# v of the last two steps ahead of their gates, and gate turns between convolution halves

## The edit

The ten bands of the last two steps are put in one list of events: bands 3 and 4 of steps 3 and 4 first, then bands 0 to 2 of step 3, then of step 4. All v turns from tile 8 on stand in the loop's round of step 3; the gates of tiles 12 to 18 come in the last round and behind it. The turns of tiles 15 to 18 stand between halves of the first two convolution blocks; two matmuls ahead of the convolution (`warm_up(WARM_MOVE, ...)`) are gone. On VectorE a tile's maxima now come ahead of the sums of the tile before it. The gates of tiles 12 to 18 are written and read in three lots by SP (before: four tiles by GpSimd's queue, three by SP's); the write and read of tiles 8 and 9 now stand behind the v transfers. Four memsets of `vTB` move from VectorE to GpSimd. Cut to its core:

```diff
-        V_AT = {(LAST, 0): STEPS[-2][:2], (LAST, 1): STEPS[-2][2:] + STEPS[-1]}
+        EVENTS = ([(g, c) for g in range(LAST - 1) for c in range(len(ZCH))]
+                  + [(g, c) for g in (LAST - 1, LAST) for c in (3, 4)] + [(g, c) for g in (LAST - 1, LAST) for c in range(3)])
+        GATES_AT = {(g + 1, c): [STEPS[g][k] for k in ks] for g in range(LAST - 1) for c, ks in ((1, [0]), (2, [1]), (3, [2, 3]))}
+        GATES_AT.update({(LAST, 2): [12], (LAST, 3): [13], (LAST, 4): [14]})
+        GATES_AT.update({(LAST + 1, c): [15 + c] for c in range(4)})
+        V_AT = {at_: ts for at_, ts in GATES_AT.items() if at_[0] < LAST - 1}
+        V_AT.update({(LAST - 1, c): [8 + 2 * c, 9 + 2 * c] for c in range(4)})
+        V_AT[LAST - 1, 4] = STEPS[LAST]
...
-        Y_BANKS = [0, 1, 4, 5, 7, 2, 3, 6]
+        Y_BANKS = [1, 2, 5, 4, 0, 7, 3, 6]
...
+            sp.wait_ge(vtok_ready, TILES)
+            to_memory(sp, v_rows, DVE_SCALES, 2, 0, v_written[2])
+            to_memory(sp, v_rows, TILES - 1, 1, 0, v_written[2])
+            sp.wait_ge(v_written[1], 16)
+            from_memory(sp, v_rows, image[1], 2 * PAIR_IMAGES, 0, v_in)
+            write_pair(sp, SPLIT // 2 - 1)
+            sp.wait_ge(v_written[2], 16 * 2)
+            from_memory(sp, v_rows, image[3], IMAGES - image[3], 0, v_in)
             read_pair(sp, SPLIT // 2 - 1)
...
-                    for t in back(g - 1, c - 1):
-                        inverse_sums(t)
...
+                    for t in GATES_AT.get((g, c), []):
+                        maxima(t)
                     if g >= LAST:
+                        for t in SUMS_AT.get((g, c), []):
+                            inverse_sums(t)
...
-            for k in range(2):
-                nc.vector.memset(vTB[k][64:128, :], 0.0).then_inc(wout_ready, 1)
...
-            dve.wait_ge(pool_in, 16 * GROUPS)
-            dve.wait_ge(g_in, 16 * GROUPS)
+            dve.wait_ge(g_in, 16 * GROUPS * 3)
...
-            warm_up(WARM_MOVE, rewarm)
-            pe.wait_ge(pairs_in, PAIRS_IN)
-            pe.wait_ge(v_in, 16 * GROUPS * 3)
+            node_sums()
+
+            BETWEEN = {(0, 0): [15], (0, 4): [16], (1, 0): [17], (1, 4): [18]}
...
-                    if n == 4:
+                    if n in (2, 3, 4):
+                        pe.wait_ge(zc_ready, len(EVENTS) - 4 + n - 1)
+                    if n == 5:
                         pe.wait_ge(w_added, 2)
...
                     for j in range(BLK):
+                        for t in BETWEEN.get((n, j), []):
+                            turn_gates(t)
+                        if n == 0 and j == 0:
+                            pe.wait_ge(vtok_ready, TILES)
+                            pe.wait_ge(pairs_in, PAIRS_IN)
+                            pe.wait_ge(v_in, 16 * GROUPS * V_READS)
```

More of the change, by code:

```diff
@@ L202, in build @@
         rewarm = wproj_sb[:, :, :].rearrange("p a b -> p (a b)")[:, 0:512]
-        WARM_START, WARM_MOVE = 2, 1
+        WARM_START = 2
         EARLY = 6
@@ L243, in build @@
         v_written = [sem(f"v_written{k}") for k in range(3)]
-        g_written = [sem(f"g_written{k}") for k in range(3)]
+        g_written = [sem(f"g_written{k}") for k in range(4)]
         v_in, g_in = sem("v_in"), sem("g_in")
-        pool_in = sem("pool_in")
         g_mid = sem("g_mid")
+        vTB_ready = sem("vTB_ready")
         part_gated, part_added = sem("part_gated"), sem("part_added")
@@ L284, in build @@
         stored = sem("stored")
-        BACK = {1: [0], 2: [1], 3: [2, 3]}
         BLOCKS_AT = {(0, 3): [0], (0, 4): [1], (1, 0): [2], (1, 1): [3], (1, 4): [4, 5], (2, 0): [6], (2, 1): [7], (2, 4): [8]}
         LAST = len(STEPS) - 1
-        V_AT = {(LAST, 0): STEPS[-2][:2], (LAST, 1): STEPS[-2][2:] + STEPS[-1]}
-        def back(g, c):
-            return [STEPS[g][k] for k in BACK.get(c, []) if 0 <= g and k < len(STEPS[g])]
+        EVENTS = ([(g, c) for g in range(LAST - 1) for c in range(len(ZCH))]
[6 more added lines that the diff above has]
+        V_AT[LAST - 1, 4] = STEPS[LAST]
+        EXPS_AT = {at_: ts for at_, ts in GATES_AT.items() if at_[0] < LAST - 1}
+        EXPS_AT.update({(LAST - 1, c + 1): GATES_AT[LAST - 1, c] for c in (1, 2, 3)})
+        EXPS_AT.update({(LAST, 3): [12], (LAST, 4): [13], (LAST + 1, 0): [14, 15], (LAST + 1, 1): [16], (LAST + 1, 2): [17], (LAST + 1, 3): [18]})
+        SUMS_AT = {(g, c + 1): ts for (g, c), ts in GATES_AT.items() if g < LAST}
+        SUMS_AT.update({(LAST, 3): [12], (LAST, 4): [13], (LAST + 1, 0): [14], (LAST + 1, 1): [15], (LAST + 1, 2): [16],
+                        (LAST + 1, 3): [17], (LAST + 1, 4): [18]})
         def at(g, k):
@@ L299, in pairs_of, with event @@
             return list(range(STEPS[g][0] // 2, STEPS[g][-1] // 2 + 1))
-        def order(g, k):
-            return (k + 3) % len(ZCH) if g == LAST else k
+        def event(g, c):
+            return EVENTS[len(ZCH) * g + c]
+        GATES_IN = [max(n for n, (s, ch) in enumerate(EVENTS) if s == g and ch <= 2) + 1 for g in range(LAST + 1)]
+        V_IN = [max(n for n, (s, ch) in enumerate(EVENTS) if s == g and ch >= 3) + 1 for g in range(LAST + 1)]
         def projected(ch):
@@ L319, in ahead, with turned_at, normalised_at @@
             return list(range(n if n == first else n + 1, min(n + 2, end)))
-        def turned_in(g, c):
-            return pairs_of(g)[c - 2:c - 1] if g < len(STEPS) and c >= 2 else []
+        def turned_at(g, c):
+            if g >= LAST - 1:
+                return pairs_of(LAST) if (g, c) == (LAST - 1, 0) else []
+            return pairs_of(g + 1)[c - 2:c - 1] if c >= 2 else []
+        def normalised_at(g, c):
+            if (g, c) == (LAST - 2, 4):
+                return STEPS[LAST]
+            return at(g + 1, 2 * c - 2) + at(g + 1, 2 * c - 1) if c and g < LAST - 1 else []
         PAIRS = [ts[k:k + 2] for ts in STEPS for k in range(0, len(ts), 2)]
@@ L328, in build @@
                  for s in range(0, IMAGES, 2 * PAIR_IMAGES) for a, b in ((0, 8), (8, 14)) if s + a < IMAGES]
-        def v_at(g, c):
-            return V_AT.get((g, c), []) if g >= LAST else back(g - 1, c)
         def staged(t, n=1):
-            if t == TILES - 1:
-                return spare[:, BATCH:BATCH + 1]
-            return (spare if t // BATCH == LAST - 1 else stage)[0:ROWS, t % BATCH:t % BATCH + n]
+            if t >= SPARE:
+                m = (0, 1, 2, 3, 0, 1, 4)[t - SPARE]
+                return (spare_w if DVE_SCALES <= t < DVE_SCALES + 2 else spare)[:, m:m + n]
+            return stage[0:ROWS, t % BATCH:t % BATCH + n]
         def v_words(t):
@@ L499, in _ @@
                 sp.dma_start(dst, src).then_inc(w_late, 16)
-            for p in range(SPLIT // 2):
+            for p in range(SPLIT // 2 - 1):
                 write_pair(sp, p)
@@ L517, in _ @@
[L517 to L525, removed]
@@ L526, in _ @@
-            sp.wait_ge(v_written[1], 16 * 2)
-            from_memory(sp, v_rows, image, IMAGES - image, 0, v_in)
-            sp.wait_ge(g_written[2], 16)
[L529 to L534, removed]
+            image = [t // 2 * PAIR_IMAGES for t in (SPLIT, SPARE, SPARE + 2, DVE_SCALES)] + [IMAGES]
@@ new lines, in _ @@
+            sp.wait_ge(vtok_ready, SPARE)
+            to_memory(sp, v_rows, SPLIT, 2, 0, v_written[0])
+            sp.wait_ge(vtok_ready, DVE_SCALES)
+            to_memory(sp, v_rows, SPARE, BATCH, 0, v_written[1])
+            sp.wait_ge(v_written[0], 16)
+            from_memory(sp, v_rows, image[0], PAIR_IMAGES, 0, v_in)
+            sp.wait_ge(vtok_ready, TILES)
+            to_memory(sp, v_rows, DVE_SCALES, 2, 0, v_written[2])
+            to_memory(sp, v_rows, TILES - 1, 1, 0, v_written[2])
@@ new lines, in _ @@
+            sp.wait_ge(v_written[1], 16)
[3 more added lines that the diff above has]
+            from_memory(sp, v_rows, image[3], IMAGES - image[3], 0, v_in)
+            read_pair(sp, SPLIT // 2 - 1)
+            sp.wait_ge(gate_ready, SPARE)
+            to_memory(sp, gate_rows, SPLIT, 2, D, g_written[0])
+            sp.wait_ge(g_written[0], 16)
+            from_memory(sp, gate_rows, image[0], PAIR_IMAGES, 1, g_mid)
@@ new lines, in _ @@
+            for k, t in enumerate((SPARE, SPARE + 2)):
+                sp.wait_ge(gate_ready, t + 2)
+                to_memory(sp, gate_rows, t, 2, D, g_written[1 + k])
+            sp.wait_ge(g_written[1], 16)
+            from_memory(sp, gate_rows, image[1], PAIR_IMAGES, 1, g_in)
+            sp.wait_ge(gate_last, TILES - DVE_SCALES)
+            to_memory(sp, gate_rows, DVE_SCALES, 2, D, g_written[3])
+            to_memory(sp, gate_rows, TILES - 1, 1, D, g_written[3])
+            sp.wait_ge(g_written[2], 16)
@@ L535, in _ @@
+            from_memory(sp, gate_rows, image[2], PAIR_IMAGES, 1, g_in)
+            sp.wait_ge(g_written[3], 16 * 2)
+            from_memory(sp, gate_rows, image[3], IMAGES - image[3], 1, g_in)
             for p in range(len(PAIRS)):
@@ L583, in position_0 @@
                 n = len(ZCH) * g + c
```

(108 more changed lines are left out.)

18 lines of the change are left out of this document (6 added, 12 removed).

## What the kernel has to compute

```python
z = (u @ W_lin.T + b_lin).transpose(0, 2, 1)           # u = layernorm(h), 576 channels
z = conv1d(z, conv_w, taps=3, per channel) + conv_b
xs = [z[:, i * d:(i + 1) * d] for i in range(2)]       # the two gates' inputs
v = z[:, 2 * d:] + u.transpose(0, 2, 1)
for i in range(2):
    v = v + jax.nn.softmax(xs[i], axis=1) * _fft_conv(h[i][None], v, Bmat[i])
v = v.transpose(0, 2, 1)
h = h + v + v @ W_out.T + b_out
h = h + fff(layernorm(h))                              # tree of 21 nodes
```

## Baseline

| what | value |
|---|---|
| time, median of 3 runs | 191.37 us (188.28 to 191.37) |
| profiled execution, its own time | 189.33 us |
| its span | 186.7 us |
| mean granted TensorE clock | 0.982 |
| PE busy | 167.7 us (90%) |
| DVE busy | 124.9 us (67%) |
| ACT busy | 80.4 us (43%) |
| POOL busy | 54.5 us (29%) |
| DMA | 26.88 MB, mean 144 GB/s |

### Profiler output for the unedited kernel

The page is one execution under the profiler, slowest core; times in us unless marked ns, Lnnn a source line. Parts: engine busy times, 40 slices in busy tenths (PEclk is TensorE's granted clock), DMA queues, the critical chain, the costliest instruction groups (busy, mean ns, idle before and its releaser), DMA issues.

```text
span 186.7 us, 2938 instructions
## 1 busy us (share of the span) xinstructions
PE 167.7 (90%) x932; PEld 136.0 (73%) x932; DVE 124.9 (67%) x365; ACT 80.4 (43%) x223; POOL 54.5 (29%) x101
## 2 busy tenths in 40 slices
PE   6689969999999999999976769999999879969992
PEld 2589856675777667754555657999999577859982
DVE  4174734666688769768997955878986525677641
ACT  2100021248975596467591743000000189997431
POOL 7602020004103364337556581400000004335300
PEclk9999999999999999999999966999999999999999
DMA  6999768997771257435766997790000000000544
GB/s 202 334 385 405 271 141 187 160 177 188 206 230 49 70 177 209 106 69 158 207 167 191 250 203 242 182 171 6 0 4 0 2 2 0 4 0 0 111 143 151
DMA packets 19622, 26.88 MB, mean 144 GB/s; under 512 B 5370, under 2 KB 14562, under 8 KB 19275
## 3 DMA queue, kind: packets, MB, share of 16 engines
q1 hardware_dynamic: 18808, 24.59, 47.5%
q0 software_dynamic: 656, 1.73, 3.8%
q10 hardware_dynamic: 144, 0.39, 0.8%
HBM read 19.39 MB, written 7.31 MB: 143 GB/s over the span
## 4 chain that ended last, share of the span: by engine, by line
PE 69%; ACT 11%; DVE 7%; issue 4%; DMA 4%; POOL 2%; SPq 1%; DVEq 0%; ACTq 0%; POOLq 0%
PE bank L1172 17%; PE bank L1037 17%; PE bank L1071 16%; ACT zc L702 6%; DMA xbuf<-in_xT 4%; PE bank L1228 3%; PE bank L1086 3%; PE bank L1227 2%; PE bank L1021 2%; PE bank L1202 2%; DVE zc L792 2%; DVE nmax L800 1%; PE bank L1203 1%; DVE zc L795 1%; ACT stage L660 1%
## 5 line engine op out<-in xcount | busy, mean ns | idle before, releaser
L1172 PEld LDWEIGHTS bank<-VG,toep_sb 111*111 111x111 f32 x256 | 31.8, 181 | 2.0 <-issue 1.2
L1172 PE MATMUL bank<-VG,toep_sb 111*111 111x128 f32 (+1 forms) x256 | 32.6, 292 | 0.0
L702 ACT COPY zc<-bank 64x144 f32<-64x144 f32 (+1 forms) x54 | 14.1, 262 | 34.7 <-PE bank L1190 33.5
L1071 PE MATMUL bank<-uTA,wlinA_sb 128*128 128x504 f32 (+5 forms) x50 | 23.7, 556 | 1.0 <-ACT uTB L626 0.7
L641 ACT ACTIVATE zc<-bank,convw_sb 128x504 f32<-128x504 f32 (+5 forms) x25 | 18.2, 733 | 14.6 <-PE bank L1071 14.5
L1071 PE MATMUL bank<-uTB,wlinB_sb 128*128 128x504 f32 (+5 forms) x50 | 23.4, 549 | 0.0
L792 DVE SCALAR_TENSOR_TENSOR zc<-bank,convw_sb,zc 128x490 f32<-128x490 f32 (+3 forms) x25 | 16.9, 677 | 8.2 <-ACT zc L641 8.2
L1037 PE MATMUL bank<-wproj_sb,xbuf 128*127 128x192 f32 x108 | 19.9, 335 | 2.0 <-DMA xbuf<-in_xT 1.1
L1037 PE MATMUL bank<-wproj_sb,VG 128*127 128x192 f32 x120 | 21.0, 327 | 0.4 <-DVE h L752 0.4
L1037 PEld LDWEIGHTS bank<-wproj_sb,xbuf 128*127 128x127 f32 x108 | 18.0, 194 | 4.2 <-issue 1.6
L1037 PEld LDWEIGHTS bank<-wproj_sb,VG 128*127 128x127 f32 x120 | 19.6, 189 | 2.0 <-issue 2.0
(11 more groups left out here) (111 smaller groups left out, 276.1 us busy)
## 6 DMA issues: line engine op xcount, KB each, us to landing
VG<-in_xT SPq DMA_DIRECT2D x10, 381.0 KB, 9.3
xbuf<-in_xT SPq DMA_DIRECT2D x8, 381.0 KB, 16.7
token_rows<-stage SPq DMA_DIRECT2D x5, 567.0 KB
VG<-token_rows SPq DMA_DIRECT2D x15, 189.0 KB
toep_sb<-filter_rows SPq DMA_DIRECT2D x3, 660.8 KB
out_rows<-h SPq DMA_DIRECT2D x9, 189.0 KB
toep_sb<-filter_rows SPq DMA_DIRECT2D x3, 327.8 KB
strip_sb<-filter_rows SPq DMA_DIRECT2D x3, 327.8 KB
```

The lines of the kernel that those rows point to most:

```text
L702: nc.scalar.copy(to, src[:, g, :, 1:]).then_inc(vT_copied, 1)
L1071: ins = mm(z_bank(n)[0:m, cols], w[0:rows, c0:c0 + m], src[0:rows, g % 2, cols], start=a, stop=not a)
L1172: ins = mm(y_block(n)[:, :, j:j + wide], toep[i][:, d, :], V3[:, :, d:d + wide], start=True, stop=True)
```

## A guess before measuring

Ahead of the convolution a chain with VectorE hardly resting was taken to bound, then TensorE's queue order. A 5.0 us earlier start, less 1.5 for turns and about 1 for the clock, was put at net 3: 188.2 us, range 184.8 to 191.6.

## Timing with the edit

Slower: a run takes 2.7% more time than it did.

| | before | after |
|---|---|---|
| time, median | 190.23 us (4 runs, 188.28 to 191.37) | 194.04 us (4 runs, 193.58 to 196.73) |
| profiled execution, its own time | 189.33 us | 193.58 us |
| its span | 186.7 us | 191.8 us |

The changed kernel is slower: ratio 1.0274, 95% interval 1.0209 to 1.0338. Either kernel has a faster and a slower state, and the ratio compares the faster runs, which leaves out the two of the kernel before at 191.37 us; so it is larger than the medians would make it.

The account below looks back on a forecast made before the run.

Parts of the forecast that it names:

- The convolution starts at 108.9, v having landed by then: Convolution start behind tile 15's gate turn: put at 108.9 us, 5.0 us earlier, with v's last words written by 103.2 before.
- The cadence of the last maxima runs beside the first two blocks: VectorE's last three maxima, 2.2 to 2.3 us apart before, were to run alongside the first two convolution blocks.
- A convolution that starts earlier ends earlier: Convolution's end: taken to be set by TensorE, since VectorE, gating from 120.05 us, still waited for it near the end.
- The price of what was given back: Inside the convolution: three gate turns at 0.5 us each, 1.5 us, and about 1 us for the lower granted clock.
- the four memsets lay off the path: Four memsets leaving VectorE: 2.0 us of work, claimed to be off the path.
- The sum: Whole kernel: start 5.0 us earlier, less 1.5 us and about 1 us; net gain 2 to 4 us, say 3.
- The way to slower: Convolution waits for tiles 8 and 9's read, landing at 115 or later with cold clock: 195 us; slower 0.10.

## Looking back

### Why the prediction was wrong

**The cause.** The convolution cannot begin before all of v and the read of tiles 8 and 9 have landed. The change put the write of that pair behind the v transfers in the one queue: it left at 104.91 us instead of 96.10 and took 5.84 us, the queue issued the read only behind its end, and the read landed at 116.05 instead of 105.22. The first block started at 116.14 instead of 113.87. The ninth block of the convolution, behind which both kernels take nearly the same time, began at 134.92 instead of 130.16: 4.76 of the 5.1 us that the span grew. Of these the later start is 2.27; three gate turns inside the first blocks are 1.32, slower blocks 0.79, a wait for the last gates 0.38.

That the pair's place holds the start is shown by runs. In four kernels (the changed one; with the last turns ahead of the convolution; with four tiles' gates on GpSimd's queue; with early gates read in place of the late ones) putting the pair's write and read early brought the ninth block 1.9 to 3.5 us forward, counted from a write ahead of all that was edited, and lowered the ratio each time: from 1.0274 to 1.0211 by itself, from 1.019 to 1.0075 with the turns ahead. (The two intervals of each pair overlap; it is the four together that show it.) The other 2.5 us are read from the trace and not taken apart by a run: with the turns out of the first eight blocks these still lasted 17.7 and 18.2 us in two kernels, against 18.4 with them and 16.3 before.

**"The convolution starts at 108.9, v having landed by then"** is the step that failed. It counted TensorE's and VectorE's work ahead of the turn of tile 15 (that turn came at 109.60, 1.1 us later than before, which was near enough) and took the landing of the data for granted. In the kernel before, v's last words were written at 103.2, but its last read landed only at 113.40, 0.47 us ahead of the convolution; the chain that ended last shows TensorE alone and hides this. In the changed kernel v landed at 111.75, so that even with the pair in place the start could have come 2.1 us earlier at most, and not 5.0. The pair then took to 116.05. VectorE wrote v's last words at 102.1, only 1.05 us earlier than before. One reason in the trace: v of tile 10 waits 1.77 us for a staging slot that the write of tiles 6 and 7 holds to 93.33; before, v came to that slot after the write had ended.

```profile
93.42 0.18 DVE L846 COPY scores<-bank 127x21 f32<-127x21 f32 x1 [1.77 <-DMA token_rows<-stage]
```

**"The cadence of the last maxima runs beside the first two blocks"**: it does, and it is shorter (1.5 us a tile instead of 2.3). But gate turns that stand between the halves of a block also wait for what the block waits for. VectorE idled 7.62 us ahead of tile 16's maxima, in a time in which TensorE was idle too.

**"A convolution that starts earlier ends earlier"** held for the kernel before, where VectorE took up the late images at 127.4 without a wait. With the last three turns behind the first block's wait, the last gates were scaled at 124.1 us instead of 116.4. That made their read a second bound: it landed at 133.92, and the ninth block waited 0.38 us for it beyond its own late start. Doing away with that read alone, by having late images take gates that were written early, gave nothing (196.0 us, against 194.0), since the pair still held the start. Making the gates earlier alone, with the turns of tiles 16 to 18 ahead of the first block, did not bring the late images forward either (taken up at 134.35 instead of 133.94): their writes and reads stood in the one queue behind the pair's and those of tiles 10 and 11.

**The price of what was given back** came out right: three turns 1.32 us against 1.5 forecast, slower blocks 0.8 us against 1 for the lower clock. These are shares of the trace: with the turns moved ahead of the convolution the first eight blocks took only 0.2 to 0.7 us less. TensorE had idled from 110.2 to 116.1, and its granted clock had fallen to 0.50, the 1.2 GHz level; in the kernel before the two matmuls of filling and the first blocks had brought it back at 115 to 116. That the four memsets lay off the path was not tried by itself. The sum has a slip that did not decide anything: 5.0 less 1.5 less 1 is a gain of 2.5 us, 188.9 from 191.4, where 3 and 188.2 were put down.

**The way to slower** was named as it came: the pair landing at 115 or later, 195 us; measured 116.05 and 194.0. It was given one chance in ten and priced by a busy queue, 83%. That figure is the share of the transfer engines from 104 to 120; in the changed kernel it was lower there, 61%:

```profile
104.00:120.00 16.00, 9.06 (x51) 7.77 (x50) 7.15 (x17) 5.95 (x23) 5.73 (x12) 0.79 0.61 163
```

What made the pair late was a wait in the queue's program. The diff shows that the pair's write follows a wait for the last v, and the trace of before shows that the queue takes 3.8 us for that write before its read can leave (96.10 to 99.88) and 5.3 us more to the landing (105.22). Behind 103.2, when the last v was written, that is some 112, behind the turn of tile 15: an estimate from the trace of before alone.

**The three lots**, the last part of the change, are not to blame. Put alone into the kernel before, they cost nothing (189.26 us beside 189.41). Putting the old route back into the changed kernel, GpSimd's queue for four of the seven tiles, made it 199.7 us (ratio 1.054): one write for four tiles has to wait for the last of them, and that one was scaled at 122.3 us instead of 111.7. The Trainium skill says in "DMA: Bandwidth & Descriptors", section "Issuing engines are not separate DMA queues", that starting transfers on several engines saves only the time on the sequencer that starts them. The lots in the kernel before agree with that, 189.26 against 189.41 us. The same page of the Trainium skill, in "Two DMAs through the same engine are not ordered", tells the author to make the issuing engine wait for the first transfer's semaphore before it issues the one that depends on it. Both kernels do so, and the trace shows what it costs in one queue: the pair's read left at 110.77, 0.02 us behind the end of its write, and everything behind it in that queue left later still.

What stays open: with the pair early and the turns ahead, 0.75% is left, 3.0 us at the ninth block in the profile, of which 1.9 us are slower blocks and 0.86 us the late gates. No run kept the clock up, so that the clock is what slows the blocks is argued from the granted clock and not tried. The wait for the staging slot stands in all nine traces with the changed order (1.65 to 3.16 us) and not in that of the kernel before; no run took it away.

### What to carry to other kernels

When work is moved ahead, follow its data to the end, through the queue that carries it: a transfer placed behind a wait in an in-order queue is as late as that wait, however early its own data is ready. Work that is put between the halves of a waiting block waits with it; what needs nothing from that wait belongs ahead of it. Ask when data lands, not when it was written: the chain that ended last shows only the last of several bounds, and here another one, the landing of v, ended 0.47 us ahead of it. Where runs scatter by as much as an edit is worth, count from a point in the trace that stands ahead of the edit: that showed 1.9 us where the median showed nothing.

### What the runs showed of the hardware that was not expected

- Writing the same pair to DRAM took 3.8 us from issue to the queue's next step where the kernel before issues it, and 5.84 us between the reads of v; in three variants it was 5.8 to 6.1 us.
- A wait of TensorE before the convolution was paid twice here. With 2.5 us of idle time at 93 to 96 us, in the run with the pair early, the granted clock fell to 0.57 in mean over the next 4 us, and v, whose chain runs through that stretch, was late.
- The last gates' read by SP's queue took 3.5 us when it was alone, and 5.9 to 8.5 us in three runs beside the read of four tiles' gates that GpSimd's queue had started.
